# The softmax's shifts through a staging tile and two DMAs, maxima 20 scores ahead, expert offsets loaded one tile sooner

## The edit

In the attention, ScalarE makes one copy of all 128 partitions (128x512 bf16) from the transposed maxima to a new tile `shiftT` with two places; SyncE then issues two DMAs, one for each head's three rows, into the tile of queries. A chunk's first score waits for these two DMAs. The maxima run 20 ahead instead of 16, and the transposes and the copy come before score 26 instead of 28. In the first expert layer, VectorE loads the offset of the next tile's weights right after the present tile's weight copy.

```diff
@@ first expert layer, VectorE
-            def fetch(j):
-                at = dve.value_load(r0.weight_at[0:1, j:j + 1], min_val=0, max_val=(EXPERTS - 1) * STRIDE0)
-
+            def weights_of(j):
+                return dve.value_load(r0.weight_at[0:1, j:j + 1], min_val=0, max_val=(EXPERTS - 1) * STRIDE0)
+
+            def fetch(j, at):
                 nc.vector.tensor_copy(wt[:, j % R, :], WB[:, bass.ds(at, STRIDE0)]).then_inc(w_ready, 1)
             for j in range(R - 1):
-                fetch(j)
+                fetch(j, weights_of(j))
+            ahead = weights_of(R - 1)
             for j in range(SLOT_TILES0):
                 if j + R - 1 < SLOT_TILES0:
                     if j:
                         dve.wait_ge(y_out, j)
-                    fetch(j + R - 1)
+                    fetch(j + R - 1, ahead)
+                if j + R < SLOT_TILES0:
+                    ahead = weights_of(j + R)
                 dve.wait_ge(y_ready, j + 1)
@@ attention
-    AHEAD = 16
+    AHEAD = 20
-    SHIFTS_AT, COPY_AT = 28, 4
+    SHIFTS_AT, COPY_AT = 26, 4
+        shiftT = sb("shiftT", [P, 2, CHUNK], BF16)
+        shift_placed = [sem(f"shift_placed{par}") for par in range(2)]
+        placed_until = lambda m: 16 * 2 * (m // 2 + 1)
@@ attention, SyncE
+            def place_shifts(m):
+                pair, c = divmod(m, QC)
+                sp.wait_ge(shift_in, m + 1)
+                for h in range(2):
+                    rows = slice(h * HEAD_ROWS + SHIFT, h * HEAD_ROWS + SHIFT + PARTS)
+                    sp.dma_start(queries[pair % 2][rows, c * CHUNK:(c + 1) * CHUNK], shiftT[rows, m % 2, :]).then_inc(shift_placed[m % 2], 16)
+
+            place_shifts(0)
             for n in range(NCHUNKS):
                 pair, c = divmod(n, QC)
                 if c == 0 and 1 <= pair < NPAIRS - 1:
                     sp.wait_ge(p_used, n * S // G)
                     load_rows(k, sp, U, pair + 1, 0, q_loaded[(pair + 1) % 2])
                     load_rows(k, sp, U, pair + 1, 1, k_loaded[(pair + 1) % 2])
+                if n + 1 < NCHUNKS:
+                    place_shifts(n + 1)
                 place_sums(n)
@@ attention, TensorE: free_bank
-                        pe.wait_ge(shift_in, 2 * (m + 1))
+                        pe.wait_ge(shift_in, m + 1)
@@ attention, TensorE: score
                 if s == 0:
-                    pe.wait_ge(shift_in, 2 * (n + 1))
+                    pe.wait_ge(shift_placed[n % 2], placed_until(n))
@@ attention, ScalarE: take_shifts
                 act.wait_ge(shiftT_ready, m + 1)
-                pair, c = divmod(m, QC)
-                for h in range(2):
-                    rows = slice(h * HEAD_ROWS + SHIFT, h * HEAD_ROWS + SHIFT + PARTS)
-                    nc.scalar.activation(queries[pair % 2][rows, c * CHUNK:(c + 1) * CHUNK],
-                                         bank[rows, bank_of("shifts", m), 0:HALF].bitcast(BF16), ACT.Copy).then_inc(shift_in, 1)
+                if m >= 2:
+                    act.wait_ge(shift_placed[m % 2], placed_until(m - 2))
+                nc.scalar.activation(shiftT[:, m % 2, :], bank[:, bank_of("shifts", m), 0:HALF].bitcast(BF16), ACT.Copy).then_inc(shift_in, 1)
```

## The computation

```python
# block 0: linear attention s, and a top-2-of-8 expert layer
for e in range(E):                       # every token goes to 2 of 8 experts
    h = relu(xs @ W1[e] + b1[e])
    y = y + (e_sorted == e) * (h @ W2[e] + b2[e])
x = x + s * silu(y_gathered)
# block 1: softmax attention, 16 heads of 8, sequence 2048, batch 2
scores = einsum('bqhd,bkhd->bhqk', q, k)
attn = softmax(scores, axis=-1)          # exp(score - maximum of the row) / sum
out = einsum('bhqk,bkhd->bqhd', attn, v)
x = x + (out @ wo.T) * silu(top1_experts(layernorm(x)))
```

## Where the time went without the edit

| | |
|---|---|
| time, median of 3 runs | 1867.01 us (1866.68 to 1868.07) |
| profiled execution, its own time | 1866.96 us |
| span of its profile | 1864.8 us |
| busy over the span: TensorE, VectorE, ScalarE, GpSimd | 88%, 82%, 76%, 17% |
| attention, 700 to 1800 us: the same | 98%, 97%, 97%, 8% |
| granted TensorE clock, 700 to 1800 us | 1.00 |

### Its profile

One profiled execution on the slowest core, in us unless ns is written; L12 is line 12 of the kernel. 1 busy time (PEld: TensorE's weight loads), 2 busy tenths in 40 slices (PEclk: granted clock), 3 DMA queues, 4 the chain that ended last, 5 costly groups with the idle time before them and its releaser, 6 DMA issues. The chain is left out here.

```text
span 1864.8 us, 40224 instructions
## 1 busy us (share of the span) xinstructions
PE 1639.4 (88%) x15695; PEld 648.0 (35%) x15695; DVE 1526.5 (82%) x1809; ACT 1415.9 (76%) x2789; POOL 312.7 (17%) x607
## 2 busy tenths in 40 slices
PE   6784879665598999999999999999999999999996
PEld 5453753254495222222222222222222222222223
DVE  4752435758845999999999999999999999999972
ACT  3012547424442799999999999999999999999995
POOL 3471007516210000000000000000000000002232
PEclk9897999757797899999999999999999999999997
DMA  8114112221131001101011010010100101101032
GB/s 252 50 52 132 35 53 52 66 63 57 44 55 38 2 4 21 17 8 20 7 19 21 4 21 10 15 21 3 22 14 11 21 4 21 20 5 32 16 61 58
DMA packets 75356, 66.45 MB, mean 36 GB/s; under 512 B 19520, under 2 KB 63552, under 8 KB 74912
## 3 DMA queue, kind: packets, MB, share of 16 engines
q1 hardware_dynamic: 69024, 51.30, 12.1%
q0 software_dynamic: 6144, 12.60, 2.4%
HBM read 25.31 MB, written 23.20 MB: 26 GB/s over the span
## 5 line engine op out<-in xcount | busy, mean ns | idle before, releaser
L1647 DVE TENSOR_REDUCE at_tops<-bank 128x1 f32<-128x1024 f32 x1024 | 1180.3, 1216 | 44.4 <-PE bank L1526 37.0
L1614 ACT ACTIVATE experts_then_probs<-bank 128x512 f32<-128x512 f32 x2048 | 1093.1, 600 | 37.4 <-PE bank L1546 22.3
L1526 PE MATMUL bank<-keys,queries 64*128 64x512 bf16 x2048 | 643.9, 388 | 12.4 <-POOL at_shift L1447 4.3
L1546 PE MATMUL bank<-queries,keys 64*128 64x512 bf16 x2048 | 630.4, 383 | 21.3 <-ACT experts_then_probs L1614 14.8
L1562 PE MATMUL bank<-experts_then_probs,values 128*32 128x256 f32 x8192 | 641.2, 390 | 0.0
L1562 PEld LDWEIGHTS bank<-experts_then_probs,values 128*32 128x32 f32 x8192 | 167.8, 108 | 367.2 <-ACT experts_then_probs L1614 294.1
L1546 PEld LDWEIGHTS bank<-queries,keys 64*128 64x128 bf16 x2048 | 129.0, 93 | 475.4 <-ACT experts_then_probs L1614 412.3
L1466 POOL CAST at_shift<-at_neg 128x8 bf16<-128x8 f32 x64 | 14.0, 218 | 1083.3 <-DVE at_neg L1640 1083.3
L1526 PEld LDWEIGHTS bank<-keys,queries 64*128 64x128 bf16 x2048 | 128.8, 94 | 50.9 <-DVE at_tops L1647 46.2
L646 DVE COPY ep_weights<-WB 128x642 f32 x72 | 35.8, 497 | 82.8 <-DVE ep_slots L657 47.8
L1606 ACT ACTIVATE queries<-bank 3x512 bf16<-3x512 bf16 x128 | 75.4, 589 | 31.7 <-PE bank L1536 28.7
(11 more groups left out here) (246 smaller groups left out, 1397.2 us busy)
## 6 DMA issues: line engine op xcount, KB each, us to landing
queries<-operand_parts SPq DMA_DIRECT2D x192, 32.0 KB
keys<-operand_parts SPq DMA_DIRECT2D x192, 32.0 KB
sorted_pairs<-zeros SPq DMA_DIRECT2D x16, 288.0 KB, 3.3
xnT<-at_sumsT SPq DMA_DIRECT2D x256, 8.0 KB
sums<-at_sumsT SPq DMA_DIRECT2D x256, 1.0 KB
ep_slots<-sorted_pairs SPq DMA_DIRECT2D x4, 768.0 KB, 7.8
made_of_pairs<-ep_slots SPq DMA_DIRECT2D x4, 768.0 KB, 3.7
sorted_tokens<-zeros SPq DMA_DIRECT2D x8, 312.0 KB, 3.4
```

What stands on the lines that cost most here:

```text
L1526: mm = nc.tensor.matmul(bank[:, unit_bank(u) + a % WIDE, :], queries[pair % 2][rows, at:at + P], keys[pair % 2][rows, kb * CHUNK:(kb + 1) ...
L1546: nc.tensor.matmul(bank[:, bank_of("score", n, s), :], keys[pair % 2][rows, at:at + P], queries[pair % 2][rows, c * CHUNK:(c + 1) * CHUNK] ...
L1614: nc.scalar.activation(probs[:, s % PR, :], bank[:, bank_of("score", n, s), :], ACT.Exp).then_inc(p_ready, 1)
L1647: nc.vector.tensor_reduce(tops[:, m % 2, h * TPC + qt, kb // WIDE:kb // WIDE + 1], bank[:, at:at + WIDE, :].rearrange("p b n -> p (b n)"), ...
```

## Measured

Change in run time: +6.8%.

The kernel with the change takes 1992.92 us (median of four runs, 1991.75 to 1994.91) against 1866.85 us before: a ratio of 1.0676 (95% interval 1.0658 to 1.0695), or 126 us more.

The account below looks back on a forecast made before the run. VectorE's reduction of the maxima was taken to set the attention's pace, with three engines nearly level. 1867 - 20 (attention) - 20 (first expert stage) + 140 (pauses) + 5 (inverses) = 1972 us, range 1930 to 2010 us.

Parts of the forecast that it names:

- the gain in the attention: Attention: one shorter ScalarE copy and shifts ready for TensorE return 20 of VectorE's 37.0 us idle before the maxima.
- TensorE stands for 10 us in the first chunk of 14 pairs: Attention, pairs 1 to 14: two DMAs issued behind the next pair's loads stop TensorE about 10 us each, 140 us.
- a landing of 2 us: Attention: the two shift DMAs land an estimated 2 us after issue, putting the shifts in place near 1178.3.
- four exponentials between the copy of the shifts and the due score: Attention: after ScalarE takes the shifts at 1165.39, four further exponentials precede the next chunk's, its score due near 1168.
- the clock: TensorE's clock after a pause: no row shows it; no size given, only room at the range's upper end.
- The gain in the first expert layer: First expert stage: loading the offset during the previous tile returns about 20 of VectorE's 82.8 us idle before weight copies.
- The reload of inverses near the end: Before the last chunks: reloading the inverses may add 5 us.
- The way in which the kernel would have become faster: Attention: both DMAs land in time even in pairs' first chunks, leaving only both gains, about 1830 us; faster 0.04.

## Looking back

### Why the prediction was right

The main cause of the measured 126 us is that a chunk's first score, a product of queries and keys that subtracts the row maximum, waits for two small DMAs that place the negated maxima (the shifts), and that SyncE can issue them only after 26 loads of the next pair of heads. TensorE stood about 10 us in each of 14 chunks. With the two DMAs issued from GpSimd's queue instead, all loads left as they were, the kernel took 1832.16 us instead of 1992.92. With the two DMAs still on SyncE's queue, but ahead of the loads, the pause moved to the next chunk, shrank to 6.1 us, and the kernel took 1934.81 us.

The forecast, 1972 us with 1930 to 2010 as its range, held in direction and main cause. That the time fell inside the range is in part luck: it put the gain in the attention at 20 us, and with that gain and the losses as measured the time would have been about 2014 us. Point by point, with "interval" for the time from one chunk's copy of the shifts to the next:

- The forecast was that TensorE stands for 10 us in the first chunk of 14 pairs, 140 us in all. That was right: its long waits for these DMAs came to 143.7 us in 14. In one such chunk TensorE got on 1.1 us after the end of their issue, where a landing of 2 us had been estimated; the score was due at 775.74, and the loads' issue ended at 783.15. The forecast also counted four exponentials between the copy of the shifts and the due score, as in the kernel before, although the change brings the copy two scores forward: there were six. The loads, too, then ended later behind the start of the copy (10.85 us, against 9.58 before), so the pause came out at the forecast size.
- What was left out of that term is the clock. Over the first 3.6 us after each of the 14 pauses the granted clock was 0.50 to 0.59, about the lower level of 1.2 GHz. In the same chunk it was 0.52, and two steps of two scores took 1.97 and 1.80 us (785.72 to 787.69 to 789.49) where a step at full clock takes 1.1 (773.45 to 774.56): about 1.6 us more per pause. An interval with a pause averages 30.28 us, 11.9 over the undisturbed 18.37, so the term measured 167 us and not 140. The forecast had said that no row of before shows the clock after such a pause, and had left room for it in the range alone. The Trainium skill says in "TensorE: Matmul & The Clock Gate", section "HAM oscillation — how this bites in real kernels", that a wait for DMA can throttle TensorE's clock and that the price is paid anew at each wait; this trace agrees, at 0.50 to 0.59 after each pause.
- The gain in the attention was mis-sized: 20 us were forecast, and 0.65 us per chunk, 41 us over 63 intervals, were there, more than the whole 37.0 us of idle that the forecast drew on. The forecast took about half of VectorE's idle time before the maxima; in undisturbed chunks that idle time vanished, and VectorE took the maxima on end. The earlier order of maxima and shifts alone brought none of it: with it and the earlier offsets the kernel before took 1848.91 us, against 1846.47 with the offsets alone. With the single copy added, the interval fell from 19.02 to 18.37.
- The gain in the first expert layer, 20 us forecast from loading each weight offset one tile sooner, was right: alone it brought 20 us (1846.47 us against 1866.53).
- The reload of inverses near the end was put at 5 us and cost 15 (33.33 - 18.37). The forecast priced only SyncE's issuing; TensorE stood until 10.66 us after the end of the two small DMAs' issue. That the 28 transfers of 64 KB issued ahead of them held them up is likely and was not tested by taking them away.

Sum with measured terms, in the profiled runs: -18.6 (expert layer) - 41 + 167 + 15 + 3 (smaller rests) = 125 us. The errors went both ways: 21 us of gain too little, 27 and 10 us of loss too little.

The way in which the kernel would have become faster, with the DMAs landing in time so that about 1830 us remain, is what issuing them from GpSimd's queue shows: 1832.16 us. The nearness of the two numbers is again in part luck, since the attention's gain was put at half its size and that kernel still pays 11.8 us in its last interval and some 14 us of scattered waits.

On the choice between queue and transfer, the Trainium skill says in "DMA: Bandwidth & Descriptors", section "Issuing engines are not separate DMA queues", that issuing from several engines saves only the sequencer's time, since all use the same DMA engines. Both halves show here: a second issuing queue took away the 14 stalls that were sequencer time, and left the last one (an interval of 30.15 us), where the small DMAs landed late from either queue. The Trainium skill calls that saved time, in the same section, usually small beside the DMA itself; here it was not, with about 17.5 us of issue for the 26 loads (1157.46 to 1174.97 in the kernel before) against 1.1 us from the end of the small DMAs' issue to TensorE's next matmul.

### What to carry to other kernels

A DMA that replaces a copy costs its place in the issuing queue's program order: list what stands ahead of it at each step, here at about 0.67 us of issue apiece, and compare with the time at which it is needed. Here it was in time in three chunks of four and held TensorE up for 10 us in the fourth. In this kernel the urgent small DMAs did better in a queue without long bursts (1832.16 us against 1992.92). A pause of TensorE is to be priced with the slower clock behind it, here 1.6 us on top of 10.

### What was not expected of the hardware

- After a pause of 9.98 us TensorE's granted clock was 0.52 for the next 3.6 us, and its matmuls took 0.60 us instead of 0.39; this made each stall about 1.6 us dearer than the wait itself.
- Two small DMAs of 3 KB each let TensorE go on 1.1 us after the end of their issue behind loads of 32 KB, and within 1.4 us among such loads, but only 10.66 and 11.95 us after it behind or among 28 DMAs of 64 KB, from either of two queues.
- VectorE, 97% busy in the attention, waited about 0.42 us in each chunk of 19.02 us (24.8 us in 59 waits from 700 to 1800 us). One copy by ScalarE instead of two, with the earlier order, took that wait away, and the chunk fell by 0.65 us to 18.37 us, at which VectorE's 16 maxima run on end (18.38 us).
